# Early-fusion transformer block on eight cores: the merged first-layer weights laid out image by image instead of interleaved

## Chip, cores, metric

The kernel runs on the 8 cores of one Trainium2 chip. Each core computes 4 of the 32 images with all weights, and no core talks to another. The metric is the device time of the slowest core in microseconds (us), so less is better.

## What is computed

Each image gives 196 patch tokens and 77 text tokens, S = 273 rows of D = 512. One attention layer comes first. The stage that this case is about is the feed-forward layer after it, whose weights differ from image to image: eight "task vectors" (E = 8) are added to the shared weights with gates g that are computed from the image itself.

```python
gh = relu(einsum('bsd,hd->bsh', x, gfc1_w) + gfc1_b)
g = (einsum('bsh,eh->bse', gh, gfc2_w) + gfc2_b).mean(axis=1)
W1m = W1 + einsum('be,efd->bfd', g, tv_W1)      # F = 2048, D = 512, one per image b
W2m = W2 + einsum('be,edf->bdf', g, tv_W2)
h = relu(einsum('bsd,bfd->bsf', x, W1m) + b1m[:, None, :])
out = einsum('bsf,bdf->bsd', h, W2m) + b2m[:, None, :]
res = x + out                                    # then a layer norm over D, and the residual
```

## The kernel before

**Precision.** A float32 product is made from two rounded parts ("high" and "low"): weights and activations are both split, and three products (high·high, low·high, high·low; `PARTS`) are summed in PSUM. So each product of a 128x128 weight tile costs three matmuls of 274 columns (SE, 273 padded).

**Stages.** `prepare_and_attend` does patches, attention and the gates' sums (0 to about 307 us of the profile). `feed_forward` does the rest. It walks the 2048 hidden features in 16 chunks of 128 (c = 0 to 15), and in each chunk over the 4 images (b). While chunk c is used, the weights of chunk c+1 are merged for all four images at once.

**Merging** (`merge`, L1120). A chunk of task-vector weights lies in SBUF with 16 features times 8 task vectors on the 128 partitions (a "stripe"), and the gates stand as a 128x64 moving operand: 16 features (`STRIPE`) times 4 images. One matmul of 64 columns so gives a stripe's 16 features for all four images, and 8 of them (16 records in the profile, which counts two for one such float32 matmul) fill one PSUM bank of 512 columns. A bank is one *unit*. The units k = 0 to 3 of a chunk are the first layer's weights (W1, one per 128 rows of D), 4 and 5 are the half of the second layer's (W2) that TensorE merges; chunk 0 has 8 units, since there the other half is merged in the same way. Three instructions take a unit from PSUM to SBUF:

- `add_base`, VectorE, L1395: adds the shared weights in PSUM
- `high_part`, ScalarE, L1208: rounds to fp32r and writes the high part into `w1` or `w2`
- `low_part`, VectorE, L1401: subtracts the high part and writes the low part

There are two PSUM banks for units, so the merge of a unit waits until the low part of the unit two before it is done. The other half of W2 is made off TensorE: VectorE begins each image's sum (`begin_sum`, L1437), ScalarE makes products of task vectors with gates (`make_products`, L1278, 28 in a chunk), GpSimd adds them in pairs (`add_products`, L1334, 14 in a chunk), and ScalarE and VectorE split the sum into its parts (L1231 and `pool_low_part`, L1442). `begin_sum` runs for chunk c+2 while chunk c is used, so it occurs in chunks 0 to 13 only (and, for chunk 1, during the first merges).

**Using the weights.** `hidden_units` (L1134) is the first layer for one image: 12 matmuls, each with 128 columns of `w1` as the stationary weights and 274 columns of activations moving; relu (L1216) and rounding (L1224) on ScalarE and the low part (`low_hidden`, L1407) on VectorE follow. `outputs` (L1155) is the second layer for one image: 12 matmuls on `w2`, then `add_outputs` (L1419) adds to the running output `acc`, in two instructions of two banks each.

**Order.** Every engine runs its own fixed list. TensorE's in chunk c is, with Mk for the merge of unit k of chunk c+1, F1(b) for `hidden_units` and F2(b) for `outputs`:

    M0 F1(1) M1 F2(0) | M2 F1(2) F2(1) | M3 F1(3) M4 F2(2) | M5 F1(0 of chunk c+1) F2(3)

VectorE's list in the same chunk is: two `add_outputs` of the image before, `add_base(0)`, `low_part(0)`, `low_hidden(1)`, `add_base(1)`, `add_outputs`, `low_part(1)`, `pool_low_part` | `add_outputs`, `add_base(2)`, 2 `begin_sum`, `low_part(2)`, `low_hidden(2)`, `pool_low_part` | 2 `add_outputs`, `add_base(3)`, 2 `begin_sum`, `low_part(3)`, `low_hidden(3)`, `add_base(4)`, `add_outputs`, `low_part(4)`, `pool_low_part` | `add_outputs`, `add_base(5)`, `low_part(5)`, `low_hidden(0 of c+1)`, `pool_low_part`. ScalarE has one product between `high_part` and the next relu, and one between relu and the rounding after it.

**The layout that the change touches.** In `w1` the last axis is the image, so the 128 weights that one matmul of F1 loads per partition lie 4 elements (16 bytes) apart. In `w2` the last axis is the feature, so F2 loads 128 elements that lie side by side; its `high_part` and `low_part` write every element 2 KB from the one before. The two reads are:

```python
w1[c % 2][:, wk, dc, :, b]                       # L1134, tile [P, 2, DC, P, B]
w2[c % 2][:, wk, b, dc * P:(dc + 1) * P]         # L1155, tile [P, 2, B, D]
```

Of the kernel before, what the change touches and what calls it, by code (L numbers as in the profile page):

```python
# [17 lines left out]
F32R = mybir.dt.float32r  # L18
# [5 lines left out]
P = 128  # L24
# [33 lines left out]
def early_fusion(nc, x, txt, tok_w, tok_b, w_qkv, w_proj, b_proj, gfc1_w, gfc1_b, gfc2_w, gfc2_b,  # L58
                 shared_W, own_b, ln_g, ln_b, tv_W1, tv_W2, tv_W2_pool, tv_b, tv_ln_g, tv_ln_b, out):
    B, _, KC, NPATCH = x.shape  # L60
    S = NPATCH + txt.shape[1]
    SE = S + S % 2
    D = txt.shape[2]
    DC = D // P
# [6 lines left out]
    STRIPE = P // E  # L71
# [826 lines left out]
    def feed_forward(scope):  # L898
        def sb(name, shape, dt=F32):
            return scope.enter_context(nc.sbuf_tensor(name, shape, dt))  # L900
# [7 lines left out]
        def stripes(c, k):  # L908

            return range(STRIPES) if k < DC else range((k - DC) * STRIPES, min((k - DC + 1) * STRIPES, W2_STRIPES if c else DC * STRIPES))  # L910

        def first_unit(c):
            return units(0) + (c - 1) * units(1) if c else 0


        w1 = [sb(f"w1_{k}", [P, 2, DC, P, B], F32R) for k in range(2)]
        w2 = [sb(f"w2_{k}", [P, 2, B, D], F32R) for k in range(2)]
        gates = sb("gates", [P, STRIPE, B])
        pool_gates = sb("pool_gates", [P, B, E])
        ge = sb("ge", [E, B])  # L920
        spread = sb("spread", [E, B, E])
# [3 lines left out]
        x2 = [sb(f"x2_{b}", [P, 2, DC, SE], F32R) for b in range(B - 2)] + xT  # L925
# [37 lines left out]
        def merge_bank(c, k):  # L963
            return (first_unit(c) + k) % 2 if c else k


        REP_BANK, GE_BANK, POOL_GATES_BANK = 7, 6, 5

        def hidden_bank(b):
            return 2 + b % 2  # L970
# [9 lines left out]
        def merged(c, k, part):  # L980

            if k < DC:
                return w1[c % 2][:, part, k]
            return w2[c % 2][:, part, :, stripes(c, k)[0] * STRIPE:(stripes(c, k)[-1] + 1) * STRIPE].rearrange("p b d -> p d b")


        PAIRS = B // 2
# [16 lines left out]
            return (c, b + 1) if b + 1 < B else (c + 1, 0)  # L1004

        def in_bank(c, k):
            return ps[:, merge_bank(c, k), 0:len(stripes(c, k)) * STRIPE * B].rearrange("p (f b) -> p f b", b=B)


        BEFORE, AFTER = ((0,), (2,), (3,), (5,)), ((1,), (), (4,), ())  # L1010
# [11 lines left out]
        with nc.Block() as block:  # L1022
# [58 lines left out]
            def _(pe):  # L1081
# [22 lines left out]
                def merge(c, k):  # L1104

                    if c == 0 and k == 0:
                        pe.wait_ge(first_ld, 16 * 4)
                        pe.wait_ge(gates_ready, 2)
                    if c:
                        pe.wait_ge(tv_ld[k], 16 * c)  # L1110
                    if c == 0 and k == POOL_GATES_BANK:

                        pe.wait_ge(gates_ready, 4)
                    if c:

                        pe.wait_ge(low, k + 1 if c == 1 and k < 2 else first_unit(c) + k - 1)
                    width = STRIPE * B
                    for n, g in enumerate(stripes(c, k)):
                        lhs = tv1[:, k, g, :] if k < DC else tv2[:, g, :] if g < W2_STRIPES else tv_rest[:, g - W2_STRIPES, :]
                        m = pe.matmul(ps[:, merge_bank(c, k), n * width:(n + 1) * width], lhs,  # L1120
                                      gates[:].rearrange("p f b -> p (f b)"), start=True, stop=True)
                    m.then_inc(merge_mm, 1)

                def hidden_units(c, b):
                    if c == 0 and b < B - 2:
                        pe.wait_ge(x2_ld[b], 16)
                    pe.wait_ge(low, first_unit(c) + DC)
                    if B * c + b >= 2:

                        pe.wait_ge(hid_low, B * c + b - 1)  # L1130
                    n = 0
                    for wk, xk in PARTS:
                        for dc in range(DC):
                            m = pe.matmul(ps[:, hidden_bank(b), 0:SE], w1[c % 2][:, wk, dc, :, b], x2[b][:, xk, dc, :],  # L1134
                                          start=(n == 0), stop=(n == 3 * DC - 1))
                            n += 1
                    m.then_inc(ff1_mm, 1)
# [43 lines left out]
                for k in range(units(0)):  # L1181
                    merge(0, k)
                hidden_units(0, 0)
                for c in range(CHUNKS):

# [16 lines left out]
            def _(act):  # L1202
                def high_part(c, k):
                    act.wait_ge(based, first_unit(c) + k + 1)
                    if c >= 2:

                        act.wait_ge(*((ff1_mm, B * (c - 1)) if k < DC else (ff2_mm, 2 * B * (c - 1))))
                    nc.scalar.copy(merged(c, k, 0), in_bank(c, k)).then_inc(high, 1)  # L1208
# [143 lines left out]
            def _(dve):  # L1352
# [8 lines left out]
                def make_gates():  # L1361

                    dve.wait_ge(mix_mm, 1)
                    dve.tensor_tensor(gates[:], stripe_mask[:].unsqueeze(2).to_broadcast([P, STRIPE, B]),
                                      ps[:, REP_BANK, 0:B].unsqueeze(1).to_broadcast([P, STRIPE, B]),
                                      ALU.mult).then_inc(gates_ready, 1)
                    dve.wait_ge(mix_mm, 2)
                    dve.tensor_scalar(ge[:], ps[0:E, GE_BANK, 0:B], 1.0 / S, None, ALU.mult).then_inc(gates_ready, 1)
                    dve.wait_ge(gates_ready, 2)
                    dve.tensor_tensor(spread[:], ge[:].unsqueeze(2).to_broadcast([E, B, E]),  # L1370
                                      ident[0:E, 0:E].unsqueeze(1).to_broadcast([E, B, E]), ALU.mult).then_inc(gates_ready, 1)
# [18 lines left out]
                def add_base(c, k):  # L1390
                    if c:
                        dve.wait_ge(base_ld[c % 2], 16 * ((c + 1) // 2))
                    dve.wait_ge(merge_mm, first_unit(c) + k + 1)
                    shared = base[c % 2][:, k // DC, k % DC * P:k % DC * P + len(stripes(c, k)) * STRIPE]
                    dve.tensor_tensor(in_bank(c, k), in_bank(c, k),  # L1395
                                      shared.unsqueeze(2).to_broadcast([P, shared.shape[1], B]),
                                      ALU.add).then_inc(based, 1)

                def low_part(c, k):
                    dve.wait_ge(high, first_unit(c) + k + 1)  # L1400
                    dve.tensor_tensor(merged(c, k, 1), in_bank(c, k), merged(c, k, 0).bitcast(F32), ALU.subtract).then_inc(low, 1)  # L1401
# [153 lines left out]
    def kept(name, shape, dt=F32):  # L1555
        return whole.enter_context(nc.sbuf_tensor(name, shape, dt))

    ps = whole.enter_context(nc.psum_tensor("ps", [P, 8, 512], F32))
# [13 lines left out]
    stripe_mask = kept("stripe_mask", [P, STRIPE])  # L1572
# [14 lines left out]
    with whole:  # L1587
        with ExitStack() as scope:
            prepare_and_attend(scope)
        end_phase()  # L1590
        with ExitStack() as scope:
            feed_forward(scope)
# [71 lines left out]
```

## Time and profile before

| | us |
|---|---|
| time, median of 3 runs | 821.12 (818.88 to 822.35) |
| span of the profiled execution, slowest core (core 6) | 816.6 |
| spans of the 8 cores | 808.9 to 816.6 |
| feed-forward, chunk 0 from its first F1 (341.0 to 380.5) | 39.5 |
| chunks 1 to 14 (380.5 to 774.8) | 394.3, or 28.16 for one |
| chunk 15 and the end (774.8 to 816.6) | 41.8 |

The profile is one execution, of which the span is what its records give, from the first to the last instruction; the median of the runs is 4.5 us above that span. Busy shares of the whole span are PE 93%, its weight loads (PEld) 86%, VectorE (DVE) 65%, ScalarE (ACT) 58%, GpSimd (POOL) 41%. They are means over stages that differ, so the stretch of chunks 1 to 14, which is nearly half of the span and repeats one pattern 14 times, is what is to be read. Times in the trace are from the start of the span. A record's duration includes the latency of its instruction; the distance between starts of neighbours is what one costs its engine. In the chain of work, a "piece" is a run of instructions of one line, and its length is what it occupies of the end-to-end time.

### The profile page before, as it was taken

The page shows a single profiled execution, that of the slowest core. Times are in us where ns is not written, and L with a number is a line of the kernel's source. Part 1 is how long each engine was busy: PE and PEld are TensorE (multiplying, and loading weights), DVE is VectorE, ACT ScalarE, POOL GpSimd, SP SyncE. Part 2 cuts the span into 40 slices and gives each one's busy share as a digit, 9 for nine tenths or more (in the row PEclk, how much of TensorE's full clock was granted, in tenths as well). Part 3 has the DMA queues.
Part 4 walks back from the last instruction along what each step waited for, and adds up shares of the span by engine and source line. Part 5 has one row for each costly group of instructions (what it writes and reads, how often), then busy time and mean ns, then how long its engine had stood idle before and what let it go on. Part 6 is the DMA issues. An engine that isn't in the chain of part 4 may idle for free.

```text
span 816.6 us, 13110 instructions; the slowest of 8 cores (808.9 to 816.6 us)
## 1 busy us (share of the span) xinstructions
PE 760.2 (93%) x4736; PEld 704.7 (86%) x4736; DVE 531.8 (65%) x929; ACT 471.7 (58%) x1071; POOL 331.4 (41%) x261
## 2 busy tenths in 40 slices
PE   3788999999999979999999999999999999999990
PEld 2467878878878768999999999999999999999990
DVE  2584764673671533545887787788778878877648
ACT  3445725644655611455766767676767677676443
POOL 0323111210110010265666656566666666566305
PEclk9898999999998975579999999999999999999995
DMA  8600012001007006155535643654465355444103
GB/s 240 201 1 1 1 35 87 1 23 68 1 1 259 1 28 244 56 201 183 188 122 181 199 164 114 219 183 133 152 206 178 130 183 192 166 136 133 54 3 110
DMA packets 25218, 97.54 MB, mean 119 GB/s; under 512 B 3250, under 2 KB 3378, under 8 KB 21826
## 3 DMA queue, kind: packets, MB, share of 16 engines
q1 hardware_dynamic: 25154, 96.71, 35.9%
q8 instruction: 38, 0.62, 0.3%
q14 instruction: 26, 0.21, 0.1%
HBM read 89.98 MB, written 6.72 MB: 118 GB/s over the span
## 4 chain that ended last, share of the span: by engine, by line
PE 59%; DVE 2%; ACT 1%; issue 0%; DVEq 0%
PE ps L1120 23%; PE ps L1134 23%; PE ps L1155 12%; PE ps L1153 1%; PE ps L1179 0%; DVE out_stats L1466 0%; DVE tv_pool L1476 0%; DVE tv L1483 0%; PE ps L1171 0%; ACT sums L1249 0%; DVE products L1490 0%; ACT tv_pool L1237 0%; PE ps L1088 0%; DVE tv L1490 0%; DVE shifts L1461 0%
## 5 line engine op out<-in xcount | busy, mean ns | idle before, releaser
L1334 POOL TENSOR_TENSOR sums<-sums,products 128x512 f32<-128x512 f32 x210 | 269.5, 1302 | 197.1 <-ACT products L1278 189.8
L1120 PE MATMUL ps<-gates,tv 128*128 128x64 f32 x1536 | 194.3, 284 | 0.0
L1120 PEld LDWEIGHTS ps<-gates,tv 128*128 128x128 f32 x1536 | 193.6, 204 | 0.1
L1278 ACT ACTIVATE products<-tv_pool,pool_gates 128x256 f32<-128x256 f32 x420 | 186.6, 501 | 0.3 <-POOL sums L1334 0.3
L1208 ACT CAST w<-ps 128x512 fp32r<-128x512 f32 x98 | 74.4, 759 | 111.0 <-DVE ps L1395 109.3
L1155 PE MATMUL ps<-hid,w 128*128 128x274 f32 x768 | 113.7, 295 | 0.0
L1155 PEld LDWEIGHTS ps<-hid,w 128*128 128x128 f32 x768 | 103.7, 192 | 0.0
L1401 DVE TENSOR_TENSOR w<-ps,w 128x512 fp32r<-128x512 f32 x98 | 80.3, 819 | 34.8 <-ACT w L1208 34.8
L1134 PE MATMUL ps<-x,w 128*128 128x274 f32 x384 | 98.4, 408 | 0.0
L1134 PE MATMUL ps<-xT,w 128*128 128x274 f32 x384 | 98.3, 405 | 0.0
L1134 PEld LDWEIGHTS ps<-xT,w 128*128 128x128 f32 x384 | 92.6, 329 | 0.0
L1134 PEld LDWEIGHTS ps<-x,w 128*128 128x128 f32 x384 | 92.6, 329 | 0.0
L1395 DVE TENSOR_TENSOR ps<-ps,base 128x512 f32<-128x512 f32 x98 | 68.5, 699 | 33.2 <-PE ps L1120 30.7
L1419 DVE TENSOR_TENSOR acc<-ps,acc 128x546 f32<-128x546 f32 x120 | 84.0, 722 | 1.6
L320 POOL TENSOR_TENSOR h<-h,norm_bias 98x512 f32<-98x512 f32 (+1 forms) x12 | 15.0, 1276 | 140.4 <-DVE rows L735 140.4
L1437 DVE SCALAR_TENSOR_TENSOR sums<-tv_pool,pool_gates,base 128x256 f32<-128x256 f32 x60 | 70.9, 1218 | 0.0
L814 DVE RECIPROCAL denoms<-denoms 128x274 f32<-128x274 f32 x16 | 29.9, 1867 | 61.2 <-ACT denoms L601 61.2
L1407 DVE TENSOR_TENSOR hid<-ps,hid 128x274 fp32r<-128x274 f32 x64 | 28.4, 443 | 61.2 <-ACT hid L1224 61.2
L1216 ACT ACTIVATE ps<-ps,biases 128x274 f32<-128x274 f32 x64 | 29.6, 463 | 62.3 <-PE ps L1134 62.2
L586 ACT ACTIVATE probs<-ps,exp_bias,exp_scale 98x274 f32<-98x274 f32 (+1 forms) x96 | 54.9, 580 | 14.9 <-PE ps L439 13.0
L458 PE MATMUL ps<-probs,v 98*128 98x274 f32 (+1 forms) x192 | 60.5, 403 | 3.1 <-DVE denoms L817 3.1
L390 PE MATMUL ps<-tok_wT,patches 128*98 128x512 f32 x144 | 39.7, 436 | 14.0 <-ACT tok_wT L651 12.5
(165 smaller groups left out, 941.8 us busy)
## 6 DMA issues: line engine op xcount, KB each, us to landing
tv<-tv_W SPq DMA_DIRECT2D x90, 512.0 KB, 5.0
tv_pool<-tv_W_pool SPq DMA_DIRECT2D x16, 1024.0 KB, 5.1
base<-shared_W SPq DMA_DIRECT2D x16, 512.0 KB, 4.8
raw_patches<-x SPq DMA_DIRECT2D x4, 588.0 KB, 5.2
x_scratch<-xT SPq DMA_DIRECT2D x2, 1096.0 KB, 6.0
x<-x_scratch SPq DMA_DIRECT2D x2, 1096.0 KB, 11.1
v<-w_qkv SPq DMA_DIRECT2D x2, 1024.0 KB, 14.4
tv<-tv_W SPq DMA_DIRECT2D x1, 2048.0 KB, 11.2
```

The costliest lines, as they stand in the source:

```text
L458: m = pe.matmul(ps[:, PV_BANKS[hd % 3], 0:SE], v[p][0:n, s, hd, :], probs[0:n, hd % PROBS, s, :], start=(s == 0), stop=(s == NT - 1))
L586: nc.scalar.activation(probs[0:n, hd % PROBS, s, :], ps[0:n, k % 2, 0:SE], ACT.Exp, bias=exp_bias[p][0:n, s, hd:hd + 1], scale=exp_scale[p ...
L1120: m = pe.matmul(ps[:, merge_bank(c, k), n * width:(n + 1) * width], lhs, gates[:].rearrange("p f b -> p (f b)"), start=True, stop=True)
L1134: m = pe.matmul(ps[:, hidden_bank(b), 0:SE], w1[c % 2][:, wk, dc, :, b], x2[b][:, xk, dc, :], start=(n == 0), stop=(n == 3 * DC - 1))
L1155: m = pe.matmul(ps[:, 4 + dc, 0:SE], w2[c % 2][:, wk, b, dc * P:(dc + 1) * P], hid[:, (B * c + b) % HIDDEN_SLOTS, hk, :], start=(n == 0 an ...
L1208: nc.scalar.copy(merged(c, k, 0), in_bank(c, k)).then_inc(high, 1)
L1278: nc.scalar.activation(products[:, n // 2 % PRODUCTS, k], tv_pool[tc % 2][:, e], ACT.Copy, scale=pool_gates[:, 2 * pair + k, e:e + 1]).the ...
L1334: nc.gpsimd.tensor_tensor(total, total, products[:, m % PRODUCTS], ALU.add).then_inc(pooled, 1)
L1395: dve.tensor_tensor(in_bank(c, k), in_bank(c, k), shared.unsqueeze(2).to_broadcast([P, shared.shape[1], B]), ALU.add).then_inc(based, 1)
L1401: dve.tensor_tensor(merged(c, k, 1), in_bank(c, k), merged(c, k, 0).bitcast(F32), ALU.subtract).then_inc(low, 1)
L1419: dve.tensor_tensor(acc[:, b, 2 * u:2 * u + 2, :], ps[:, output_banks(u), 0:S], before, ALU.add).then_inc(added, 1)
L1437: dve.scalar_tensor_tensor(total, tv_pool[c % 2][:, e], pool_gates[:, b, e:e + 1], total if e else base[c % 2][:, 1, W2_D:], ALU.mult, ALU ...
```

## The change

The axes of `w1` and of the moving gates are exchanged: `w1` is now [.., image, feature], so that one image's 128 weights of the first layer lie side by side, and the gates' 64 columns are in the order image, feature. A PSUM bank of a unit then holds, for each of its 8 stripes, 4 images of 16 features. Both `w1` and `w2` are written in runs of 16 elements (64 bytes), where before `w1` was written as one run of 512 and `w2` in single elements. No instruction is added, removed or moved on any engine.

```diff
-        w1 = [sb(f"w1_{k}", [P, 2, DC, P, B], F32R) for k in range(2)]
+        w1 = [sb(f"w1_{k}", [P, 2, DC, B, P], F32R) for k in range(2)]
-        gates = sb("gates", [P, STRIPE, B])
+        gates = sb("gates", [P, B, STRIPE])
@@ merged
-                return w1[c % 2][:, part, k]
-            return w2[c % 2][:, part, :, stripes(c, k)[0] * STRIPE:(stripes(c, k)[-1] + 1) * STRIPE].rearrange("p b d -> p d b")
+                return w1[c % 2][:, part, k].rearrange("p b (g f) -> p g b f", f=STRIPE)
+            return w2[c % 2][:, part, :, stripes(c, k)[0] * STRIPE:(stripes(c, k)[-1] + 1) * STRIPE]\
+                .rearrange("p b (g f) -> p g b f", f=STRIPE)
@@ in_bank
-            return ps[:, merge_bank(c, k), 0:len(stripes(c, k)) * STRIPE * B].rearrange("p (f b) -> p f b", b=B)
+            return ps[:, merge_bank(c, k), 0:len(stripes(c, k)) * STRIPE * B].rearrange("p (g b f) -> p g b f", b=B, f=STRIPE)
@@ merge
-                                      gates[:].rearrange("p f b -> p (f b)"), start=True, stop=True)
+                                      gates[:].rearrange("p b f -> p (b f)"), start=True, stop=True)
@@ hidden_units
-                            m = pe.matmul(ps[:, hidden_bank(b), 0:SE], w1[c % 2][:, wk, dc, :, b], x2[b][:, xk, dc, :],
+                            m = pe.matmul(ps[:, hidden_bank(b), 0:SE], w1[c % 2][:, wk, dc, b, :], x2[b][:, xk, dc, :],
@@ make_gates
-                    dve.tensor_tensor(gates[:], stripe_mask[:].unsqueeze(2).to_broadcast([P, STRIPE, B]),
-                                      ps[:, REP_BANK, 0:B].unsqueeze(1).to_broadcast([P, STRIPE, B]),
+                    dve.tensor_tensor(gates[:], stripe_mask[:].unsqueeze(1).to_broadcast([P, B, STRIPE]),
+                                      ps[:, REP_BANK, 0:B].unsqueeze(2).to_broadcast([P, B, STRIPE]),
@@ add_base
-                                      shared.unsqueeze(2).to_broadcast([P, shared.shape[1], B]),
+                                      shared.rearrange("p (g f) -> p g f", f=STRIPE).unsqueeze(2)
+                                      .to_broadcast([P, len(stripes(c, k)), B, STRIPE]),
```

The change shows only in shapes. On VectorE, from the low part of unit 4 to the low part of unit 0 of the next chunk (w_0 and w_1 are the two buffers of `w1` and `w2` alike, in turn by chunk), the program has before:

```order
372 L1401 TENSOR_TENSOR w_0<-ps,w_0 128x128x4
373 L1442 TENSOR_TENSOR w_0<-sums,w_0 128x256
374 L1419 TENSOR_TENSOR acc<-ps,acc 128x546
375 L1395 TENSOR_TENSOR ps<-ps,base 128x512
376 L1401 TENSOR_TENSOR w_0<-ps,w_0 128x128x4
377 L1407 TENSOR_TENSOR hid<-ps,hid 128x274
378 L1442 TENSOR_TENSOR w_0<-sums,w_0 128x256
379 L1419 TENSOR_TENSOR acc<-ps,acc 128x546 x2
380 L1395 TENSOR_TENSOR ps<-ps,base 128x512
381 L1401 TENSOR_TENSOR w_1<-ps,w_1 128x512
382 L1407 TENSOR_TENSOR hid<-ps,hid 128x274
```

And at the same place in the changed kernel:

```order
372 L1403 TENSOR_TENSOR w_0<-ps,w_0 128x8x4x16
373 L1444 TENSOR_TENSOR w_0<-sums,w_0 128x256
374 L1421 TENSOR_TENSOR acc<-ps,acc 128x546
375 L1396 TENSOR_TENSOR ps<-ps,base 128x512
376 L1403 TENSOR_TENSOR w_0<-ps,w_0 128x8x4x16
377 L1409 TENSOR_TENSOR hid<-ps,hid 128x274
378 L1444 TENSOR_TENSOR w_0<-sums,w_0 128x256
379 L1421 TENSOR_TENSOR acc<-ps,acc 128x546 x2
380 L1396 TENSOR_TENSOR ps<-ps,base 128x512
381 L1403 TENSOR_TENSOR w_1<-ps,w_1 128x8x4x16
382 L1409 TENSOR_TENSOR hid<-ps,hid 128x274
```

Nothing moved: the low parts of the W2 units (128x128x4, single elements) and of the W1 units (128x512, one run) have become the same 128x8x4x16, runs of 16. Line numbers grow by one or two.

## Rows read from the trace of the kernel before

**Rows 1.** Stretches: us, then each engine's busy us (instructions), PE clock, DMA share, GB/s.
```profile
341.00:380.50 39.50, 39.50 (x238) 39.50 (x238) 20.71 (x33) 23.98 (x55) 20.52 (x17) 0.81 0.61 214
380.50:774.80 394.30, 394.30 (x2690) 394.30 (x2689) 302.89 (x444) 272.35 (x631) 245.20 (x191) 1.00 0.48 158
```

**Rows 2.** The same view, one chunk alone (PE, PEld, DVE, ACT, POOL).
```profile
521.33:549.52 28.19, 28.19 (x194) 28.19 (x193) 21.97 (x33) 19.79 (x47) 18.00 (x14) 1.00 0.49 164
```

**Rows 3.** Chain of work in that chunk: start, length of piece, engine, line, count.
```profile
543.55 1.73 PE ps L1120 x16
545.28 2.88 PE ps L1134 x12
548.17 1.52 PE ps L1155 x12
```

**Rows 4.** Lines L1134, L1155: count, duration min/median/max in ns, first and last start.
```profile
L1134 PEld LDWEIGHTS ps<-x,w x384: 309/330/337, 341.0 to 777.3; 128*128 128x128 f32 x192
...
L1155 PEld LDWEIGHTS ps<-hid,w x768: 187/190/334, 353.9 to 793.0; 128*128 128x128 f32 x192
```

**Rows 5.** Chain of work while the granted clock is at half.
```profile
344.23 3.31 PE ps L1120 x16
347.54 2.91 PE ps L1134 x12
...
354.32 0.68 PE ps L1155 x3
```

**Rows 6.** Timeline of DVE: start, us, line, shapes, idle before and releaser.
```profile
523.34 0.70 DVE L1395 TENSOR_TENSOR ps<-ps,base 128x512 f32<-128x512 f32 x1
524.69 0.69 DVE L1401 TENSOR_TENSOR w<-ps,w 128x512 fp32r<-128x512 f32 x1 [0.65 <-ACT w L1208]
...
531.87 2.86 DVE L1437 SCALAR_TENSOR_TENSOR sums<-tv_pool,pool_gates,base 128x256 f32<-128x256 f32 x2
...
538.05 2.25 DVE L1437 SCALAR_TENSOR_TENSOR sums<-tv_pool,pool_gates,base 128x256 f32<-128x256 f32 x2
...
544.88 0.42 DVE L1442 TENSOR_TENSOR w<-sums,w 128x256 fp32r<-128x256 f32 x1
...
547.70 1.09 DVE L1401 TENSOR_TENSOR w<-ps,w 128x512 fp32r<-128x512 f32 x1 [1.15 <-ACT w L1208]
549.40 0.44 DVE L1407 TENSOR_TENSOR hid<-ps,hid 128x274 fp32r<-128x274 f32 x1 [0.61 <-ACT hid L1224]
```

**Rows 7.** Timeline of ACT in the same chunk.
```profile
524.07 0.59 ACT L1208 CAST w<-ps 128x512 fp32r<-128x512 f32 x1 [0.60 <-DVE ps L1395]
...
546.58 1.09 ACT L1208 CAST w<-ps 128x512 fp32r<-128x512 f32 x1 [0.48 <-DVE ps L1395]
...
548.20 0.46 ACT L1216 ACTIVATE ps<-ps,biases 128x274 f32<-128x274 f32 x1 [0.26 <-PE ps L1134]
548.59 0.50 ACT L1278 ACTIVATE products<-tv_pool,pool_gates 128x256 f32<-128x256 f32 x1
548.99 0.37 ACT L1224 CAST hid<-ps 128x274 fp32r<-128x274 f32 x1
```

**Rows 8.** Lines L1437 and L1442: min/median/max in ns.
```profile
L1437 DVE SCALAR_TENSOR_TENSOR sums<-tv_pool,pool_gates,base x60: 473/1452/1507, 325.5 to 736.0; 128x256 f32<-128x256 f32 x60
...
L1442 DVE TENSOR_TENSOR w<-sums,w x60: 414/416/424, 373.9 to 783.5; 128x256 fp32r<-128x256 f32 x60
```

**Rows 9.** Timeline of POOL: the first start of the stage, and two in the chunk.
```profile
329.45 1.27 POOL L1334 TENSOR_TENSOR sums<-sums,products 128x512 f32<-128x512 f32 x1 [32.11 <-ACT products L1278]
...
530.51 3.93 POOL L1334 TENSOR_TENSOR sums<-sums,products 128x512 f32<-128x512 f32 x3 [2.07 <-ACT products L1278]
...
545.04 2.65 POOL L1334 TENSOR_TENSOR sums<-sums,products 128x512 f32<-128x512 f32 x2 [2.48 <-ACT products L1278]
```

**Rows 10.** Stretches ahead of chunk 0, columns as in Rows 1.
```profile
290.00:300.00 10.00, 6.28 (x30) 6.05 (x31) 4.67 (x13) 2.17 (x6) 3.73 (x3) 0.56 0.16 50
...
340.00:350.00 10.00, 10.00 (x46) 10.00 (x46) 3.88 (x5) 6.49 (x15) 3.90 (x4) 0.50 0.60 206
```

## The prediction

> **What bounds the kernel now.** I read the stretches by stage first. In chunks 1 to 14 TensorE is busy for all of the 394.30 us, its weight loads too, at a granted clock of 1.00; VectorE works 302.89, ScalarE 272.35, GpSimd 245.20 of them [rows 1]. Next, one chunk alone, 28.19 us long: TensorE 28.19, VectorE 21.97, ScalarE 19.79, GpSimd 18.00 [rows 2]. The chain of work there runs through TensorE only, in pieces of three prices: a merged unit 1.73 us, F1 of one image 2.88, F2 of one image 1.52 [rows 3]. With the list of a chunk (6 merges, 4 F1, 4 F2) that is 10.4 + 11.5 + 6.1 = 28.0, the 28.16 of the mean chunk. So TensorE bounds this stage alone, and VectorE is next, with 6.2 us to spare in a chunk.
>
> F1 and F2 are both 12 matmuls of 128 weight columns against 274 moving columns, yet one costs 240 ns for each matmul and the other 127. What differs is the weight load: its median is 330 ns in F1 and 190 in F2 [rows 4]. The half clock shows the same from the other side. There a merge takes 3.31 us in place of 1.73 and three matmuls of F2 take 0.68, which is 2.73 for 12, but F1 takes 2.91, as at full clock [rows 5]. So F1 goes at the pace of something that does not follow the granted clock, and the 16-byte step in which it reads its weights is the one thing in which its instruction differs from that of F2.
>
> The Trainium skill bears on this, in "SBUF — State Buffer", section "Door 1: The DMA port swizzle": SBUF has 16-byte lines, and an engine needs at least two accesses in a line to hide the latency. Its next sentence sets the free stride for fp32 at 4 elements, which is exactly the stride of `w1`; by that sentence F1's weights would be read at full pace already, and the change would give nothing. By the first sentence every element is on a new line and pays. The trace sides with the first.
>
> **The change, part by part.**
>
> *Weight loads of F1.* They get the same form as those of F2 (128 fp32r side by side, 274 moving columns), so I price an F1 at F2's 1.55 (28.16 less 10.4 and 11.5, in four; the 1.52 is one such piece). Each F1 at full clock gives 2.88 - 1.55 = 1.33 us. The unknown is small: below nothing only if reading side by side were slower, which F2's row excludes.
>
> *Writes of the W2 units.* Low part: 1.09 us when elements are scattered, 0.69 when in one run [rows 6]; high part 1.09 against 0.59 [rows 7]. The new form, runs of 16, is in no row. Bounds are these two; I take the lower, since the scattered form moves 2 KB for every element and the new one for every sixteenth. So a chunk loses 2 x 0.40 = 0.8 us of VectorE and 2 x 0.50 = 1.0 of ScalarE. At the other bound the four W1 units would each gain those prices instead. `add_base` and the gates only read in another order: nothing (the gates are made once).
>
> *What TensorE would then allow:* 28.16 - 4 x 1.33 = 22.8 us a chunk.
>
> *What VectorE then asks for.* This is where I think the gain stops. Its busy time is 21.97 - 0.8 = 21.2. It also waits, in its fixed order, for round trips to ScalarE that no other work of its list fills, and these waits do not go away when TensorE is faster. Units 0 and 5: from the start of `add_base` to the start of the low part is 524.69 - 523.34 = 1.35 us, of which 0.65 idle [rows 6]. After that comes `low_hidden`, which needs high part, product, relu, product, rounding on ScalarE: the high part starts 0.73 after `add_base` [rows 6, 7], then 0.48 until the product, 0.40 until the relu (the step from a product to the next is 548.99 - 548.59), and from relu to `low_hidden` 549.40 - 548.20 = 1.20 [rows 6, 7]. That is 2.81 after `add_base`, and the low part ended at 1.35 + 0.69 = 2.04: another 0.77 idle. Twice a chunk: 2 x (0.65 + 0.77) = 2.8. Units 1 and 4 have an `add_outputs` between, which fills the gap, and units 2 and 3 have the two `begin_sum`. Sum: 21.2 + 2.8 = 24.0 us, more than the 22.8 of TensorE.
>
> *`begin_sum`.* It takes 0.47 us at least and 1.45 in the median [rows 8]. The short ones are those before GpSimd's first addition at 329.45; in the chunk shown, 2.86 for a pair with GpSimd at work all through, 2.25 where it went idle [rows 6, 9]. Now 5.1 a chunk; all four at 1.45 make 5.8, all four short 1.9. GpSimd is busy 18.0 of 28.2 now and would be 18.0 of 24, so most are slow: I add 0.4. `pool_low_part` has the same size but is 0.42 in all its 60 runs [rows 8], one of them (544.88) while GpSimd started its own at 545.04 [rows 9]. I add nothing for it; as a bound, four at the 1.45 of `begin_sum` are 4.1 us more.
>
> The rule for this is in the Trainium skill, "SBUF — State Buffer", section "Who interferes with whom": an instruction of VectorE with two SBUF inputs contends with a GpSimd instruction that reads SBUF. `begin_sum` agrees; `pool_low_part` is of that kind as well, and by the rule it slows down wherever VectorE's lag moves it into GpSimd's run. At my 0.42 the chunk is 24.4; by the rule, up to 28.5.
>
> So a chunk with `begin_sum` is 24.0 + 0.4 = 24.4 us. Chunks 1 to 13 are such; chunk 14 has no `begin_sum`, so TensorE sets it at 22.8.
>
> *Cover of the rest.* ScalarE would work 18.8 and GpSimd 18.0 of 24.4. DMA engines are busy 0.49 of the chunk and move the same bytes: 0.57.
>
> *Sum.* Chunks 1 to 13: 13 x (28.16 - 24.4) = 48.9. Chunk 14: 28.16 - 22.84 = 5.3. Chunk 0 (VectorE busy only 20.71 of 39.50 [rows 1]) has three F1 at full clock, 4.0, and two at half clock, where 2.91 becomes 2.73: 0.4. Chunk 15 has three F1 and no merges, 4.0. Together 62.6. The profiled span 816.6 becomes 754.0; the median of the runs stands 4.5 above that span, so I predict **758.5 us**.
>
> **Rivals.**
>
> *A, VectorE sets the pace* (forecast): 23.6 to 25.4 us a chunk, so 749 to 772 us. Chance 0.56.
>
> *B, TensorE keeps it*: the later VectorE slides, the more its `begin_sum` may fall where GpSimd is idle (short ones take 4 us off a chunk), and then TensorE's 22.8 to 23.6 stands: 83 to 73 us less, 738 to 749. Against it: GpSimd would be busy three quarters of the time. 0.17.
>
> *C, more than VectorE's own sum*: one to three of the four `pool_low_part` slow down like `begin_sum`, 1.0 us each, or the 16-element writes cost as scattered ones. The latter: W1 low parts 4 x 0.40 and no saving on W2 give 23.6 busy; waits become 2 x (1.15 + 0.27) at units 0 and 5, and an estimated 0.4 each at units 1 and 4 (the 1.15 [rows 6] less the `add_outputs` between): 27.2, with `begin_sum` 27.6. Range 25.4 to 27.6: 772 to 800 us. 0.18.
>
> *D, slower than before*: the clock. TensorE now waits 1.6 us in a chunk, which it did not. Granted clock was 0.56 in a stretch where it was busy 6.28 of 10 us, and stayed at 0.50 even with TensorE busy throughout in merges [rows 10]. A chunk at half clock is 6 x 3.31 + 4 x 2.73 + 4 x 2.73 = 41.7 us, 17.3 over 24.4. The whole gain is gone after 62.6 / 17.3 = 3.6 such chunks; from 4 on it is slower by over 0.5%. Against it: 93% busy is far from 63%. 0.04.
>
> *E, the change does not do what it says*: a step of 16 bytes costs nothing and F1 waits for something else, so TensorE still needs 28.16 a chunk. The time is 821. For it, nothing in the rows; against it, F2's 190 ns with the same shapes [rows 4]. 0.03. (The sentence on 4 elements in the Trainium skill, quoted above, would have it so.) The last 0.02 are for a combination that comes out at no change.
>
> **How the numbers follow.** About 0.5% (4 us) is what a measurement of this kernel can tell from no change. A, B, C and a part of the unlikely rest are faster: 0.93; same 0.03; slower 0.04. The predicted time is A's. The range goes from B's floor (all chunks at 22.8) to the middle of C, 26.3 us a chunk: 738 to 784. A's own range is 749 to 772.
>
> **What the profile of the changed kernel should show.** F1's weight loads at about 190 ns and a piece of F1 at 1.5 to 1.6 us. F1 at half clock 2.7. Low and high parts of all units near 0.69 and 0.59. A chunk of 24.4 us, VectorE busy about 21.5 of it, idle mostly ahead of low parts of units 0 and 5 and of `low_hidden`, with the releaser on ScalarE; TensorE busy about 22.8, with waits on VectorE's low parts, and the chain of work no longer TensorE alone. `begin_sum` near 1.4 in the mean. I am wrong on the bound if TensorE is still busy all through at 22.8; wrong on the price of the new writes if they are above 0.8; wrong on contention if `pool_low_part` is above 0.5; and wrong altogether if F1 stays at 2.88.

## The result, and the profile after

The changed kernel takes 737.64 us (median of 4 runs, 736.63 to 738.23) against 820.22 before: ratio 0.899, 95% interval 0.897 to 0.901. That is 82.6 us less, where 62.6 less was forecast, and 0.4 us under the low end of the range. The likeliest case (A, VectorE sets the pace) did not come; what came is B, TensorE keeps the pace. Some executions of any of these kernels have the cores of a die at a lower granted clock and take some per cent longer, and they are left out of the medians below.

The profiled execution took 738.02 us, its slowest core (core 6 again) 736.2 us of span. In the lines below, line numbers grow by one or two: L1121 merges, L1135 F1, L1156 F2, L1209 high part, L1403 low part, L1396 `add_base`, L1439 `begin_sum`, L1444 `pool_low_part`, L1335 GpSimd's additions.

The stretches of the stage, cut at the same places of the program as in [rows 1] (us, then each engine's busy us in the order PE, PEld, DVE, ACT, POOL, then PE clock, DMA share, GB/s):

```profile
345.40:376.20 30.80, 30.80 (x238) 30.80 (x238) 21.04 (x33) 22.16 (x55) 20.82 (x17) 0.92 0.74 264
376.20:698.00 321.80, 321.80 (x2692) 321.80 (x2691) 276.24 (x444) 255.57 (x632) 249.42 (x191) 1.00 0.61 193
698.00:736.00 38.00, 16.44 (x133) 15.71 (x131) 26.65 (x55) 16.35 (x42) 11.97 (x9) 0.77 0.23 76
```

| stretch of core 6 | before | after | forecast |
|---|---|---|---|
| up to the first F1 | 341.0 | 345.4 | same |
| chunk 0 | 39.5 | 30.8 | -4.4 |
| chunks 1 to 14 | 394.3 | 321.8 | -54.2 |
| chunk 15 and the end | 41.8 | 38.2 | -4.0 |

The forecast time missed by 20.9 us (758.5 against 737.6), and chunks 1 to 14 make 18.3 of them (72.5 us gained, 54.2 forecast). Chunk 0 gave 8.7 on this core, 4.3 more than forecast, since it spent less of the chunk at half clock (mean granted clock 0.92, where it was 0.81). A start 4.4 us later took that back.

One chunk alone, as [rows 2], and the lines of F1 and F2, as [rows 4]:

```profile
514.07:537.04 22.97, 22.97 (x195) 22.97 (x194) 20.02 (x32) 18.64 (x47) 18.41 (x15) 1.00 0.60 196
```
```profile
L1135 PEld LDWEIGHTS ps<-x,w x384: 187/190/334, 345.4 to 699.1; 128*128 128x128 f32 x192
...
L1156 PEld LDWEIGHTS ps<-hid,w x768: 187/189/193, 354.4 to 712.1; 128*128 128x128 f32 x192
```

The chain of work in that chunk still runs through TensorE only, as in [rows 3]:

```profile
520.85 1.73 PE ps L1121 x16
522.58 1.58 PE ps L1135 x12
524.16 1.54 PE ps L1156 x12
525.70 1.73 PE ps L1121 x16
```

F1's weight loads fell from 330 to 190 ns and its piece from 2.88 to 1.58 us. A chunk is 28.16 - 22.97 = 5.2 us shorter, which is 4 x 1.30. TensorE has no wait in it. DMA engines are busy 0.60 of the time.

VectorE in the same chunk (start, us, line, shapes, idle before and releaser), to be read beside [rows 6]:

```profile
516.71 0.68 DVE L1396 TENSOR_TENSOR ps<-ps,base 128x512 f32<-128x512 f32 x1
518.05 0.69 DVE L1403 TENSOR_TENSOR w<-ps,w 128x512 fp32r<-128x512 f32 x1 [0.65 <-ACT w L1209]
519.51 0.44 DVE L1409 TENSOR_TENSOR hid<-ps,hid 128x274 fp32r<-128x274 f32 x1 [0.77 <-ACT hid L1225]
...
522.79 0.69 DVE L1396 TENSOR_TENSOR ps<-ps,base 128x512 f32<-128x512 f32 x1
523.38 2.06 DVE L1439 SCALAR_TENSOR_TENSOR sums<-tv_pool,pool_gates,base 128x256 f32<-128x256 f32 x2
525.37 0.68 DVE L1403 TENSOR_TENSOR w<-ps,w 128x512 fp32r<-128x512 f32 x1
525.97 0.43 DVE L1409 TENSOR_TENSOR hid<-ps,hid 128x274 fp32r<-128x274 f32 x1
526.32 0.55 DVE L1444 TENSOR_TENSOR w<-sums,w 128x256 fp32r<-128x256 f32 x1
...
528.66 2.30 DVE L1439 SCALAR_TENSOR_TENSOR sums<-tv_pool,pool_gates,base 128x256 f32<-128x256 f32 x2
...
536.08 0.69 DVE L1403 TENSOR_TENSOR w<-ps,w 128x512 fp32r<-128x512 f32 x1 [0.65 <-ACT w L1209]
537.55 0.44 DVE L1409 TENSOR_TENSOR hid<-ps,hid 128x274 fp32r<-128x274 f32 x1 [0.78 <-ACT hid L1225]
```

There are two readings. The low part of unit 5 (518.05 is unit 0, of W1; 536.08 is unit 5, of W2) now takes 0.69 where it took 1.09, so a run of 16 elements is as cheap as one of 512. And the only idle times of VectorE that are left are the two round trips to ScalarE, 0.65 and 0.77, twice: the 2.8 us that the prediction worked out. The waits over chunks 1 to 14 say the same: VectorE waited on TensorE for only 2.0 us in 14 chunks. The lines give who waited for whom, us in total, times, longest:

```profile
DVE hid L1409 <- ACT hid L1225: 22.7, 31, 0.8
DVE w L1403 <- ACT w L1209: 19.6, 30, 0.7
...
DVE ps L1396 <- PE ps L1121: 2.0, 4, 1.0
```

So VectorE goes through its list with hardly a pause that is not its own, and TensorE through its list with none. That raises the question for the experiments: which of the two binds, and is the forecast of VectorE's pace (24.4 us) wrong, and in which of its parts?

### The profile page after: what moved, and what is told of

Read it like the earlier page. It is cut to its first block, busy times and chain, and to the rows that moved or that the text cites. A ratio compares the mean times of both kernels' runs of the same rounds, so it can differ in the third digit from the quotient of the medians.

```text
span 736.2 us, 13110 instructions; the slowest of 8 cores (727.6 to 736.2 us)
## 1 busy us (share of the span) xinstructions
PE 678.0 (92%) x4736; PEld 621.0 (84%) x4736; DVE 506.6 (69%) x929; ACT 452.0 (61%) x1071; POOL 335.8 (46%) x261
## 4 chain that ended last, share of the span: by engine, by line
PE 54%; DVE 2%; ACT 1%; issue 0%; DVEq 0%
PE ps L1121 25%; PE ps L1135 14%; PE ps L1156 13%; PE ps L1154 1%; PE ps L1180 1%; DVE out_stats L1468 0%; DVE tv_pool L1478 0%; DVE tv L1485 0%; PE ps L1172 0%; ACT sums L1250 0%; DVE products L1492 0%; ACT tv_pool L1238 0%; PE ps L1089 0%; DVE tv L1492 0%; DVE shifts L1463 0%
## 5 line engine op out<-in xcount | busy, mean ns | idle before, releaser
L1335 POOL TENSOR_TENSOR sums<-sums,products 128x512 f32<-128x512 f32 x210 | 274.0, 1331 | 113.9 <-ACT products L1279 102.2
L1121 PE MATMUL ps<-gates,tv 128*128 128x64 f32 x1536 | 192.0, 282 | 0.0
L1121 PEld LDWEIGHTS ps<-gates,tv 128*128 128x128 f32 x1536 | 190.8, 201 | 0.1
L1209 ACT CAST w<-ps 128x512 fp32r<-128x512 f32 x98 | 57.5, 587 | 101.5 <-DVE ps L1396 99.3
L1156 PE MATMUL ps<-hid,w 128*128 128x274 f32 x768 | 112.7, 293 | 0.0
L1156 PEld LDWEIGHTS ps<-hid,w 128*128 128x128 f32 x768 | 102.2, 189 | 0.0
L1403 DVE TENSOR_TENSOR w<-ps,w 128x512 fp32r<-128x512 f32 x98 | 67.3, 687 | 23.6 <-ACT w L1209 22.8
L1396 DVE TENSOR_TENSOR ps<-ps,base 128x512 f32<-128x512 f32 x98 | 67.5, 689 | 19.7 <-PE ps L1121 19.2
L1439 DVE SCALAR_TENSOR_TENSOR sums<-tv_pool,pool_gates,base 128x256 f32<-128x256 f32 x60 | 62.1, 1072 | 0.2 <-DMA base<-shared_W 0.2
L1135 PE MATMUL ps<-x,w 128*128 128x274 f32 x384 | 58.0, 301 | 0.0
L1135 PE MATMUL ps<-xT,w 128*128 128x274 f32 x384 | 57.1, 298 | 0.0
L390 PE MATMUL ps<-tok_wT,patches 128*98 128x512 f32 x144 | 42.6, 460 | 11.9 <-ACT tok_wT L651 11.9
L1135 PEld LDWEIGHTS ps<-x,w 128*128 128x128 f32 x384 | 51.8, 194 | 0.0
L1135 PEld LDWEIGHTS ps<-xT,w 128*128 128x128 f32 x384 | 50.7, 190 | 0.0
L390 PEld LDWEIGHTS ps<-tok_wT,patches 128*98 128x98 f32 x144 | 27.7, 197 | 25.7 <-issue 11.2
## 6 DMA issues: line engine op xcount, KB each, us to landing
v<-w_qkv SPq DMA_DIRECT2D x2, 1024.0 KB, 15.7
tv<-tv_W SPq DMA_DIRECT2D x1, 2048.0 KB, 10.4
```

What stands on the lines that cost most here:

```text
L390: m = pe.matmul(ps[0:n, tok_banks(i, p)[t], :], patches[:, xk, kc, at:at + n], tok_wT[:, wk, kc, :], start=(r + kc == 0), stop=(r == 2 and ...
L1156: m = pe.matmul(ps[:, 4 + dc, 0:SE], w2[c % 2][:, wk, b, dc * P:(dc + 1) * P], hid[:, (B * c + b) % HIDDEN_SLOTS, hk, :], start=(n == 0 an ...
L1335: nc.gpsimd.tensor_tensor(total, total, products[:, m % PRODUCTS], ALU.add).then_inc(pooled, 1)
L1396: dve.tensor_tensor(in_bank(c, k), in_bank(c, k), shared.rearrange("p (g f) -> p g f", f=STRIPE).unsqueeze(2) .to_broadcast([P, len(stripe ...
L1439: dve.scalar_tensor_tensor(total, tv_pool[c % 2][:, e], pool_gates[:, b, e:e + 1], total if e else base[c % 2][:, 1, W2_D:], ALU.mult, ALU ...
```

## The experiments

**What the step of the weight read costs.** Three kernels are the changed one with another step between the 128 weights of F1, all else as it is. The weights read are then others of the same tile, so their outputs are not the reference's. The edit for step 4 ("..." marks what is cut from a line or between lines, here and below):

```diff
-  ... w1[c % 2][:, wk, dc, b, :], x2[b][:, xk, dc, :],
+  ... w1[c % 2][:, wk].rearrange("p d b f -> p (d b f)")[:, dc * B * P + b:dc * B * P + b + 4 * P - 3:4], x2[b][:, xk, dc, :],
```

> The changed kernel with one thing undone: F1 takes its 128 weight columns 4 elements (16 bytes) apart again, from the new tile (so they are other weights of the same tile, and the output is not the reference's; the writes and all else are as in the changed kernel). Theory 1, the step of the weight read is the whole gain: weight loads of F1 back at 330 ns, F1 at 2.88 us, a chunk at 28.1, time 818 to 821. Rival, part of the gain comes from the writes in runs of 16: F1 at 2.88 but the time below 812.

> As read_step4, with a step of 2 elements (8 bytes), so that two weights lie in each 16 bytes. Theory 1 (what costs is one weight in each 16 bytes): weight loads 190 ns, F1 1.58, time 738. Rival (any step costs, in proportion): loads near 240 ns, F1 near 2.1, a chunk near 25, time near 768.

> As read_step4, with a step of 8 elements (32 bytes). Theory 1 (each weight costs one access to its 16 bytes, however far the next): as step 4, loads 330 ns, F1 2.88, time 820. Rival (cost grows with the step): loads above 400 ns, F1 above 3.5, time above 850.

Measured, one run each: step 4 816.69 us, step 2 737.81, step 8 823.73, beside a kernel before of 820.96. (The 341 to 344 us ahead of the first F1 are not touched by the step.) The weight loads of F1, min/median/max in ns, with steps of 4, 2 and 8 elements:

```profile
L1135 PEld LDWEIGHTS ps<-x,w x384: 309/330/337, 342.7 to 775.5; 128*128 128x128 f32 x192
```
```profile
L1135 PEld LDWEIGHTS ps<-x,w x384: 193/197/334, 344.1 to 698.8; 128*128 128x128 f32 x192
```
```profile
L1135 PEld LDWEIGHTS ps<-x,w x384: 313/338/347, 344.3 to 782.1; 128*128 128x128 f32 x192
```

Step 2 costs 7 ns more in a load and nothing in the time: a piece of F1 is 1.60 us there. Step 4 has everything of the old cost, and step 8 adds little (8 ns). So theory 1 holds: the price begins between two weights and one weight in 16 bytes, and does not grow in proportion after that. This agrees with a rule of the Trainium skill, "SBUF — State Buffer", section "Door 1: The DMA port swizzle", that an engine needs two accesses to a 16-byte line. A sentence there that fp32 may step 4 elements for free does not hold for the weight loads of this case (330 ns against 190).

The single run of step 4 lay 4 us under the kernel before, so it was timed again.

> read_step4 again, timed in three rounds, since its single run lay 4 us under the kernel before: what the writes in runs of 16 alone are worth while TensorE binds. Theory 1 (they lie beside TensorE's work): ratio to the kernel before 0.998 to 1.002. Rival (they give 4 us): 0.993 to 0.997.

The ratio is 1.004, its interval 1.000 to 1.009 (825.14 against 821.53 us). That is 0.2% above the range that theory 1 named, and away from the rival's side. The traces settle it: on every core of the first run of step 4 a chunk takes 28.17 us, as on every core of the kernel before, though VectorE is busy 21.26 us of it where it was 22.01. So as long as TensorE needs 28 us a chunk, the cheaper writes give nothing by themselves.

**What the writes in runs of 16 are good for.** The kernel before with the tile turned and the gates left as they were:

```diff
-        w1 = [sb(f"w1_{k}", [P, 2, DC, P, B], F32R) for k in range(2)]
+        w1 = [sb(f"w1_{k}", [P, 2, DC, B, P], F32R) for k in range(2)]
@@ merged
-                return w1[c % 2][:, part, k]
+                return w1[c % 2][:, part, k].rearrange("p b f -> p f b")
@@ hidden_units
-  ... w1[c % 2][:, wk, dc, :, b] ...
+  ... w1[c % 2][:, wk, dc, b, :] ...
```

> The kernel before with only the tile of the first layer's weights turned (image, feature), the gates' columns left in the order feature, image. So F1 reads side by side, but all six units of a chunk are written in single scattered elements. Theory 1 (VectorE's own list sets the floor, busy time plus its waits on ScalarE): 20.0 busy in the changed kernel + 6 x 0.40 = 22.4, waits 2 x (1.15 + 0.27) + 2 x 0.4 = 3.6, so 26.0 us a chunk and 738 + 13 x 3.1 = about 780 us; low parts 1.09, high parts 1.09. Rival (TensorE hides the writes): 22.9 a chunk, 738 to 742.

Measured: 777.1 us (ratio 0.946, 0.942 to 0.950), five chunks in 129.83 us, 26.0 each, as worked out. VectorE (core 0, the slowest of this run), with the low part of a W1 unit at 1.08:

```profile
505.76 0.69 DVE L1395 TENSOR_TENSOR ps<-ps,base 128x512 f32<-128x512 f32 x1
507.58 1.08 DVE L1401 TENSOR_TENSOR w<-ps,w 128x512 fp32r<-128x512 f32 x1 [1.12 <-ACT w L1208]
508.92 0.45 DVE L1407 TENSOR_TENSOR hid<-ps,hid 128x274 fp32r<-128x274 f32 x1 [0.27 <-ACT hid L1224]
```

So the writes in runs of 16 are worth 40 us, but only together with the cheap read. Without it they are worth nothing (the run before this), and the read without them gives a little over half. The sum of VectorE's busy time and its waits on ScalarE, in its own fixed order, forecast this kernel within 3 us. Its two terms were less exact than their sum, for VectorE is busy 21.95 us of a chunk (22.4 worked out) and idle 4.07 (3.6). Part of the idle time comes with the half clock that the next experiment shows: TensorE's granted clock is 0.96 in these chunks, and some of them take 26.7 us where most take 25.8.

**Which engine binds the changed kernel.** TensorE's list is made shorter, with 8 or 4 matmuls in each F1:

```diff
-                    for wk, xk in PARTS:
+                    for wk, xk in PARTS[:2]:
...
```

(`PARTS[:1]` for 4 matmuls. Each F1 leaves out one or two of the three products.)

> The changed kernel with 8 matmuls in each F1 instead of 12 (the product with the low part of the activations is left out). TensorE's own list is then 22.9 - 4 x 0.53 = 20.8 us a chunk. Theory V (VectorE's list is as long as TensorE's already: 20.0 busy and 2.9 of waits on ScalarE): a chunk stays at 22.5 to 22.9 and the time at 731 to 736. Theory T (only TensorE binds, VectorE has slack): 20.8 a chunk, time about 704.

> The changed kernel with 4 matmuls in each F1 (two of the three products left out). TensorE's list is 18.7 us a chunk. Theory V: VectorE's pace shows plainly, 22.5 to 22.9 a chunk, time 728 to 735, VectorE idle only on ScalarE. Theory T with a floor of VectorE further down: a chunk between 18.7 and 22, time 675 to 720.

Measured: 735.13 us with 8 matmuls, 738.38 with 4 (738.38 is above the 728 to 735 of theory V, for the reason below). Taking 2.1 us of work a chunk from TensorE gave 2.5 us in the whole program (ratios to the kernel before of 0.897 and 0.899, with intervals that overlap), and none of it in the middle chunks: twelve of them take 23.15 us each on core 0, where they take 22.98 in the changed kernel. Ten are of 22.8 to 23.0 us, and two of 24.5 raise the mean. In the kernel with 8 matmuls one chunk, from a pair of `begin_sum` to the same pair of the next, is 22.91 us. In the kernel with 4, on core 1, which had the granted clock at 1.00 in that stretch, one is 22.89. The rows are of this second kernel, core 1; the first and the last are the two starts of the same pair:

```profile
501.97 2.03 DVE L1439 SCALAR_TENSOR_TENSOR sums<-tv_pool,pool_gates,base 128x256 f32<-128x256 f32 x2
...
514.65 0.69 DVE L1403 TENSOR_TENSOR w<-ps,w 128x512 fp32r<-128x512 f32 x1 [0.65 <-ACT w L1209]
516.11 0.44 DVE L1409 TENSOR_TENSOR hid<-ps,hid 128x274 fp32r<-128x274 f32 x1 [0.77 <-ACT hid L1225]
...
524.86 2.03 DVE L1439 SCALAR_TENSOR_TENSOR sums<-tv_pool,pool_gates,base 128x256 f32<-128x256 f32 x2
```

Theory V holds for the pace. VectorE's own is 22.9 us a chunk, the same as TensorE's 22.97 to a tenth, and TensorE now waits on it. In the kernel with 8 matmuls (who waited for whom, 400 to 660 us):

```profile
PE ps L1121 <- DVE w L1403: 12.1, 11, 1.6
```

There was a second effect. The kernel with 4 matmuls does less work and is slower than the one with 8 (two runs each, 738.54 and 738.23 against 735.47 and 734.79). When TensorE waited 1.76 us ahead of a merge, the merge and the work behind it ran at half clock (the same core 1, timeline of TensorE, and the stretch around it with a granted clock of 0.83):

```profile
482.70 1.79 PE L1156 MATMUL ps<-hid,w 128*128 128x274 f32 x12
486.25 3.37 PE L1121 MATMUL ps<-gates,tv 128*128 128x64 f32 x16 [1.76 <-DVE w L1403]
```
```profile
480.00:490.00 10.00, 8.24 (x57) 8.04 (x57) 9.61 (x16) 7.38 (x19) 7.56 (x6) 0.83 0.72 238
```

That merge takes 3.37 us in place of 1.89. On this core TensorE waited for 1.7 to 2.0 us ahead of a merge 12 times between 385 and 655 us, and 10 of these waits were followed by half clock. With 8 matmuls, core 1, there were 8 waits of 1.6 us up to 670 us, and 5 of them were. A chunk of the kernel with 4 takes 22.9 us without such a stretch and 24.0 with one. This is the mechanism of rival D, at a small scale. It is absent from the changed kernel, where TensorE does not wait.

**What the contention with GpSimd is worth.** GpSimd's additions are cut to 16 columns an image, alone and with 8 matmuls in F1:

```diff
-... nc.gpsimd.tensor_tensor(total, total, products[:, m % PRODUCTS], ALU.add).then_inc(pooled, 1)
+... nc.gpsimd.tensor_tensor(total[:, :, 0:16], total[:, :, 0:16], products[:, m % PRODUCTS, :, 0:16], ALU.add).then_inc(pooled, 1)
```

> The changed kernel with GpSimd's additions cut from 256 to 16 columns per image (a part of the sums is left out). Theory (a begin_sum waits until the addition that GpSimd is running has ended): all begin_sum at 0.48 us, 1.9 instead of 4.3 in a chunk; TensorE keeps the pace, so the time stays at 736 to 738 and VectorE's idle time grows by 2.4 a chunk. Rival (VectorE binds and TensorE merely keeps up): a chunk below 22.5 and the time below 732.

> Both edits of tensor_less8 and gpsimd_short. VectorE's list is 22.9 - 2.4 = 20.5, TensorE's 20.8. Theory V with the contention as its largest part: 20.8 to 21.2 a chunk, time 704 to 710. If the contention is not what holds tensor_less8 back: 22.5 and 731 to 736, as there.

Both kernels leave out a part of the sums. The short additions alone give 736.74 us and a chunk of 22.95 us with VectorE busy 17.86 of it (20.02 in the changed kernel), as the theory had it; TensorE then binds by itself.

```profile
455.90:478.85 22.95, 22.95 (x194) 22.95 (x194) 17.86 (x33) 18.57 (x48) 3.52 (x14) 1.00 0.64 207
```
```profile
L1439 DVE SCALAR_TENSOR_TENSOR sums<-tv_pool,pool_gates,base x60: 472/476/482, 329.0 to 665.5; 128x256 f32<-128x256 f32 x60
```

Both edits together give 716.06 us (one run of two, the other took 770.38) and a chunk of 21.70 us. That is 1.2 less than with the contention, not the 2.4 expected, so the time misses the expectation by 6 us. The rows say why: behind the short `begin_sum`, `low_hidden` now waits for ScalarE in the middle images too, where nothing waited before.

```profile
518.28 0.87 DVE L1439 SCALAR_TENSOR_TENSOR sums<-tv_pool,pool_gates,base 128x256 f32<-128x256 f32 x2
519.07 0.68 DVE L1403 TENSOR_TENSOR w<-ps,w 128x512 fp32r<-128x512 f32 x1
520.48 0.44 DVE L1409 TENSOR_TENSOR hid<-ps,hid 128x274 fp32r<-128x274 f32 x1 [0.74 <-ACT hid L1225]
```

Two such waits of 0.74 are 1.5 of the 2.6 us that the two pairs (2.06 + 2.30 against 2 x 0.87) give up.

**A try at the half clock ahead of chunk 0.** The first merges, 8 units, take 27.5 us at a granted clock of 0.50. Extra matmuls were put between them. The results of these are overwritten. Version a is:

```diff
+ for columns in ({0: (4,), 4: (2,)} if c == 0 else {}).get(n, ()):
+     pe.matmul(ps[:, merge_bank(c, k), n * width:n * width + columns * P], ident_r[:],
+               ident_r[:].unsqueeze(1).to_broadcast([P, columns, P]), start=True, stop=True)
```

> The changed kernel unaltered, beside the next two on the same chip: 736 to 738 us, ratio 0.899.

> The changed kernel with extra matmuls whose results are overwritten: in each unit of the first merges (8 units ahead of chunk 0, 27.5 us at half clock) one fp32r matmul of 512 columns ahead of the first and one of 256 ahead of the fifth stripe. Theory W (the clock stays at half there because TensorE does nothing but merges, as it did with TensorE busy 10.00 of 10 us): with the fp32r work between, the clock rises inside the merges; full at once it would be 13.8 + 2.6 = 16.4 us in place of 27.5, so up to 11 us less, 726 to 735. Rival (this much does not raise it): 27.5 + 5.1 and 5 us more, 742.

> As rounded_between_a with 15 x 128 columns of fp32r work in each unit instead of 6 x 128. Theory W: 13.8 + 6.4 = 20.2 us at full clock in place of 27.5, up to 7 us less, 730 to 736; it beats version a only if a does not raise the clock. Rival: 27.5 + 12.8, 750.

Measured: changed kernel again 740.8 us (736.3 to 745.1; ratio 0.904, 0.895 to 0.912), version a 740.5 (739.4 to 747.6; 0.905, 0.898 to 0.913), version b 753.3 (749.3 to 756.7; 0.920, 0.912 to 0.929). The median of the first is 3 us above its 737.6 of before, so the lowest times say more, and these rise by 3 and by 13 us. Six of the eight cores of version a take 31.9 us for the first merges with the extra work in place of 27.3 (from the first merge to the first F1), and seven of version b 40.4, which is about the rival's sum. The two others of version a, at a granted clock of 0.81, take 19.9. Theory W falls: the extra work raised the clock of none of the cores that were at 0.50. In version b, core 2 stays at 0.50 from 310 to 340 us and core 6 at 1.00 with the same instructions (core 2 first):

```profile
310.00:340.00 30.00, 30.00 (x130) 28.14 (x131) 7.98 (x16) 4.75 (x10) 1.27 (x1) 0.50 0.49 166
```
```profile
310.00:340.00 30.00, 30.00 (x249) 29.74 (x248) 16.86 (x29) 16.08 (x37) 12.40 (x10) 1.00 0.57 218
```

And core 1 of the kernel with 4 matmuls ran its first merges, with nothing between them, in 14.44 us. These cores kept the level with which they came in, at 0.50 with rounded matmuls between the merges and at 1.00 without. Not every core did so: core 1 of the changed kernel, measured again, had a granted clock of 0.66 from 315 to 320 us, inside its first merges, and 0.50 from 320 on. What decides the level at about 305 us, where TensorE pauses between the two stages, stays open. No version tried beats the changed kernel.

## Why the prediction was wrong, by its own steps

- **What bounds the kernel before, and the price of the read: right.** Weight loads were forecast at 190 ns and are 190; F1 at 1.55 and is 1.58. (The difference that the prediction divides, 28.16 less 10.4 and 11.5, gives 1.57 in four, so the 1.55 was rounded low.) TensorE's floor was forecast at 22.8 us a chunk and is 22.97. Steps 2, 4 and 8 show that the 16-byte step is the cause, and the kernel with step 4 that nothing else in the change gives time while TensorE binds. At half clock the gain is smaller than worked out: the first F1 of chunk 0 (chain of work, at 345.72) takes 2.85 us, not 2.73.
- **The price of the new writes: right.** 0.69 and 0.59 us. The kernel with the read alone shows what scattered writes in all six units would have meant, 26.0 us a chunk.
- **The waits of VectorE on ScalarE: right**, 0.65 and 0.77 twice, 2.8 us.
- **VectorE's busy time: the step that failed.** The prediction summed 21.2 + 2.8 + 0.4 = 24.4 us, put it above TensorE's 22.8 and so let VectorE set the pace. VectorE's own pace is 22.9, and TensorE's 22.97 still sets the chunk. Two terms of the 24.4 were too large. First, `begin_sum`: 5.1 + 0.4 = 5.5 us a chunk were taken and 55.72 us for 52 of them, 4.3 a chunk, were measured. That is 1.2 us. Second, the rest of the list: 16.1 us taken, 20.02 - 4.36 = 15.7 measured. VectorE paused 12.7 times in a chunk before and 4.3 times after. A record behind which the engine idles counts with its full latency, while one with the next right behind it overlaps it by about 0.1 us (`add_base` has 0.69 us, and 0.59 after its start at 522.79 the `begin_sum` began). That is 0.4 us, net of what `pool_low_part` lost. The kernel with step 4, which has the same writes and still waits on TensorE, agrees: 21.26 less 5.16 of `begin_sum` is 16.1.
- **Why `begin_sum` came out cheaper.** The prediction added for contention because GpSimd would be busy for a larger share. The share did rise (18.0 of 28.2 to 18.4 of 23.0) and the cost fell. What counts is where in GpSimd's running addition it starts (the second line begins with the next addition, at the end of the one that was running):

```profile
523.38 0.62 DVE L1439 SCALAR_TENSOR_TENSOR sums<-tv_pool,pool_gates,base 128x256 f32<-128x256 f32 x1
```
```profile
523.68 2.91 POOL L1335 TENSOR_TENSOR sums<-sums,products 128x512 f32<-128x512 f32 x2
```

  The one that starts at 523.38 finds an addition that has 0.3 us to go, and ends about 0.3 us after it. In the kernel before, its counterpart at 531.87 came 0.12 us after an addition had begun at 531.75, had all of it ahead, and took 1.44. The second of each pair starts behind a fresh addition and takes 1.5 either way. With additions cut short all 60 take 0.48. The start of a `begin_sum` was not set on purpose in a run, but the traces bear it out one by one: of the 60 on core 6 of the kernel before, the 53 that start while an addition runs end 0.28 to 0.29 us after that addition, whether this makes them 0.77 us long or 1.51, and the 7 others take 0.47 to 0.48.

  The trace of the kernel before says so already, and the prediction read it otherwise. It put the shorter pair at 538.05 (2.25 us, [rows 6]) down to GpSimd going idle. GpSimd was at work from 536.09 to 540.02, and the first of the pair took 0.83 since it started late in an addition:

```profile
536.09 3.93 POOL L1334 TENSOR_TENSOR sums<-sums,products 128x512 f32<-128x512 f32 x3 [1.64 <-ACT products L1278]
```

- **`pool_low_part`.** The prediction kept it at 0.42, because a row showed no loss. In that row it had begun before GpSimd did, and in the kernel before that was so for all 60: 14 began 0.11 to 0.17 us ahead of an addition, 46 with none at work. It is now 0.55 in two of four places of a chunk and 0.81 once, and these end 0.28 us after the addition as well. This agrees with the rule of the Trainium skill, "SBUF — State Buffer", section "Who interferes with whom", which the prediction quoted and set aside. The loss was small (0.3 us a chunk), since it mostly fell near the end of an addition.
- **A or B.** With 22.9 for VectorE against 22.97 for TensorE the two cases meet, and that B came and not A by a tenth is luck. The prediction gave B 0.17, and saw its reason: a later VectorE may find GpSimd in another place. It took this as needing GpSimd to be idle, where it only had to be near the end of an addition.
- **The end of the range.** B's floor, all chunks at 22.84, comes to 758.5 - 13 x 1.56 = 738.2, and the range was cut off at 738. It left nothing for terms that the sum took as fixed. Chunk 0 gave 4.3 us more than the forecast on this core by the clock, its start came 4.4 later, and the distance between the span and the median, carried over as 4.5 us, is 1.4 after.

## What to carry to other kernels

Read the weight load's own duration beside that of another matmul of the same shape. Here a longer one was the layout, and a step of 16 bytes in the stationary operand cost 113 ns a matmul where the whole matmul takes 127 to 130.

To see how far an engine's relief will carry, sum the next engine's list with its round trips. With measured busy times this was good to 0.1 us in the changed kernel, and in the one with the read alone its total was, though not its two terms. It missed where a term was carried over from the kernel before (24.4 for 22.9) and where a shorter instruction uncovered a wait that it had hidden (20.5 for 21.7). So take busy times where the engine runs without gaps, and price contention by the other engine's instruction that runs at that moment, not by its share. When the second bound comes out within 7% of the first, as it did here, the range has to take in both with about even chances.

## What the runs showed of the hardware that was not expected

- A load of 128 fp32r weights took 190 ns side by side, 197 with a step of 8 bytes, 330 with 16, 338 with 32. At half clock F1 took 2.91 us with the step of 16 bytes, about the 2.88 of full clock, and 2.85 side by side.
- A VectorE instruction with two inputs in SBUF that started while GpSimd's addition ran ended about 0.28 us after that addition: 0.77 to 1.51 us for a `begin_sum` that takes 0.48 alone, 0.53 to 0.81 for a `pool_low_part` that takes 0.42.
- Less work made the program slower: 4 matmuls in F1 instead of 8 cost 3.3 us (738.38 against 735.13), with half clock behind more of TensorE's waits (1.7 to 2.0 us with 4 matmuls, 1.6 with 8).
- In the kernel with 4 matmuls the same instructions, the first merges, took 27.5 us on seven cores and 14.4 on one.
